# Idle TensorE products, an earlier turn of chunk 3, no ScalarE count in the first group, and folds one multiplication later

## The diff under test

Four things change. TensorE runs 16 idle products of 128 x 256 bf16 before its first multiplication. VectorE turns chunk 3 before it squares chunk 4. The first group's fourth slot is folded on TensorE and no longer counted by ScalarE. From the second group on TensorE multiplies chunk `k - 1` after the fold of step `k`, so that a fold comes one multiplication later. The bound's last reduction takes one instruction less, since the count now comes out in whole pairs of groups.

```diff
-LEAD = 2
+LEAD = 1
 WARM = 10
+FILL = 16
...
-    by_fold = [not (n % WIDES == WIDES - 1) for n in range(COUNTS)]
+    by_fold = [not (n >= WIDES and n % WIDES == WIDES - 1) for n in range(COUNTS)]
...
             for k in range(ALL):
                 g, c = divmod(k, CHUNKS)
+                if k == 4:
+                    turn(3)
                 if on_vector[k]:
                     square(k)
...
-                elif k == 2:
-                    turn(2)
-                elif k % 2 == 0 and k >= 4:
+                elif k in (2, 4):
+                    turn(k)
+                elif k % 2 == 0 and k > 4:
                     turn(k - 1)
                     turn(k)
...
+            idle = eye_sb[:, :].bitcast(BF16)
+            pe.wait_ge(h2_ready, X_STEPS)
+            for n in range(FILL):
+                T.matmul(work[:, 5, 0:2 * D], idle[:, 0:D], idle, start=True, stop=True)
             multiply(0)
...
                 if 2 <= k < CHUNKS:
                     multiply(k - 1)
-                elif CHUNKS < k < LAST + LEAD:
+                elif CHUNKS + LEAD - 1 <= k < LAST + LEAD:
                     multiply(k - LEAD)
```

More of the change, by code:

```diff
@@ L52, in build @@
     COUNTS = (GROUPS - 1) * WIDES
-    by_fold = [not (n % WIDES == WIDES - 1) for n in range(COUNTS)]
+    by_fold = [not (n >= WIDES and n % WIDES == WIDES - 1) for n in range(COUNTS)]
     fold_index = [by_fold[:n].count(True) for n in range(COUNTS + 1)]
     BY_ACT = 4 * (COUNTS - fold_index[COUNTS])
-    PER_TWO = 4 * by_fold[:2 * WIDES].count(False)
+    PER_TWO = 4 * by_fold[WIDES:3 * WIDES].count(False)
     PAIRS = (GROUPS - 1) // 2
-    assert BY_ACT > PAIRS * PER_TWO
+    assert BY_ACT == PAIRS * PER_TWO and GROUPS % 2 == 0 and all(by_fold[:WIDES])
+    assert all(by_fold[n] == by_fold[n + 2 * WIDES] for n in range(WIDES, COUNTS - 2 * WIDES))
     assert CHUNKS % 4 == 0 and GROUPS >= 4
@@ L93, in build @@
         s_count = sb("s_count", [D, BY_ACT])
-        bound = sb("bound", [D, 2 + GROUPS - 1 + PAIRS + 1])
+        bound = sb("bound", [D, 2 + GROUPS - 1 + PAIRS])
         bound_max = sb("bound_max", [D, 3])
@@ L429, in _ @@
                             AX.X, ALU.add).then_inc(bound_step, 1)
-            paired = 2 * D + PAIRS * PER_TWO
-            V.tensor_reduce(bound[:, GROUPS + 1:GROUPS + 1 + PAIRS], work[:, 4, 2 * D:paired]
+            V.tensor_reduce(bound[:, GROUPS + 1:GROUPS + 1 + PAIRS], work[:, 4, 2 * D:2 * D + BY_ACT]
                             .rearrange("p (g c) -> p g c", c=PER_TWO), AX.X, ALU.add).then_inc(bound_step, 1)
[L433 to L436, removed]
+            dve.wait_ge(bound_step, 3)
+            for t, cols in enumerate((slice(0, 2), slice(2, GROUPS + 1), slice(GROUPS + 1, GROUPS + 1 + PAIRS))):
                 V.tensor_reduce(bound_max[:, t:t + 1], bound[:, cols], AX.X, ALU.max).then_inc(bound_step, 1)
@@ L441, in _ @@
                 .then_inc(bound_step, 1)
+            dve.wait_ge(bound_step, 7)
+            V.tensor_tensor(bound_all[:, 1:2], bound_all[:, 1:2], bound_all[:, 2:3], ALU.add).then_inc(bound_step, 1)
             dve.wait_ge(bound_step, 8)
-            V.tensor_tensor(bound_all[:, 1:2], bound_all[:, 1:2], bound_all[:, 2:3], ALU.add).then_inc(bound_step, 1)
+            V.tensor_tensor(bound_all[:, 0:1], bound_all[:, 0:1], bound_all[:, 1:2], ALU.max).then_inc(bound_step, 1)
             dve.wait_ge(bound_step, 9)
-            V.tensor_tensor(bound_all[:, 0:1], bound_all[:, 0:1], bound_all[:, 1:2], ALU.max).then_inc(bound_step, 1)
-            dve.wait_ge(bound_step, 10)
             V.tensor_scalar(over_i[:, :], bound_all[:, 0:1], TOP + 0.5, None, ALU.is_gt).then_inc(flag_ready, 1)
@@ L734, in _ @@
             turn_back_half(0)
-            pe.wait_ge(bound_step, 7)
+            pe.wait_ge(bound_step, 6)
             for t in range(3):
```

## The computation

```python
sim = tanh(adj * adj)                       # adj 8192 x 8192, sparse, values in 0..1
filt = sim * (adj > 0)
new_adj = top_350_of_each_row(filt)         # rows with at most 350 positive entries stay whole
h2 = tanh(x @ W_proj + b_proj)              # x 8192 x 128
feat = relu(new_adj @ (h2 @ W_gcn) + b_gcn)
out = layernorm(x + feat)
```

## Where the time went without the edit

| | us |
|---|---|
| median of three runs (1012.49 to 1014.71) | 1012.49 |
| the profiled execution's own time | 1012.66 |
| its span | 1010.8 |
| TensorE busy | 989.2 |
| VectorE busy | 897.6 |
| ScalarE busy | 883.8 |
| GpSimd busy | 870.2 |
| mean of one turn on VectorE (L372) | 4.435 |
| mean of one square on VectorE (L365) | 4.401 |
| mean of one tanh on ScalarE (L507) | 3.610 |
| mean of one square on ScalarE (L474) | 3.602 |
| mean of one count on ScalarE (L495), four to a slot | 1.908 |

### Profiler output for the unedited kernel

The page is one execution under the profiler, slowest core; times in us unless marked ns, Lnnn a source line. Parts: engine busy times, 40 slices in busy tenths (PEclk is TensorE's granted clock), DMA queues, the critical chain, the costliest instruction groups (busy, mean ns, idle before and its releaser), DMA issues.

```text
span 1010.8 us, 9018 instructions
## 1 busy us (share of the span) xinstructions
PE 989.2 (98%) x3203; PEld 463.1 (46%) x3203; DVE 897.6 (89%) x415; ACT 883.8 (87%) x497; POOL 870.2 (86%) x1135
## 2 busy tenths in 40 slices
PE   8989799999999999999999999999999999999997
PEld 5544344444444444444444444444444444444686
DVE  0899899899999989999998999999899999989965
ACT  6769899898889979888897988889798888979994
POOL 6477999899998989999898999989899998988511
PEclk9999899999999999999999999999999999999999
DMA  9978989889898988889898888989888897988701
GB/s 318 347 238 283 307 282 307 292 293 303 278 322 268 301 299 291 292 290 319 271 301 297 288 296 291 318 266 302 302 285 300 289 317 264 305 300 287 237 6 33
DMA packets 167727, 282.56 MB, mean 280 GB/s; under 512 B 83072, under 2 KB 100096, under 8 KB 167680
## 3 DMA queue, kind: packets, MB, share of 16 engines
q0 software_dynamic: 147456, 269.03, 79.7%
q1 hardware_dynamic: 19648, 12.73, 4.2%
q10 hardware_dynamic: 576, 0.20, 0.1%
HBM read 277.17 MB, written 4.19 MB: 278 GB/s over the span
## 4 chain that ended last, share of the span: by engine, by line
PE 81%; ACT 5%; DVE 5%; issue 5%; DMA 2%; POOL 1%; SPq 0%; POOLq 0%; DVEq 0%; ACTq 0%
PE acc L662 75%; PE work L647 4%; ACT junk L485 2%; DVE t_tiles L372 2%; DVE a_tiles L365 2%; ACT t_tiles L507 1%; DMA a_tiles<-in_adj 1%; POOL a_tiles L794 1%; ACT junk L495 1%; PE acc L686 1%; PE work L686 1%; ACT a_tiles L474 1%; PE acc L701 1%; DMA g_sb<-in_x 1%; DVE a_tiles L384 0%
## 5 line engine op out<-in xcount | busy, mean ns | idle before, releaser
L662 PE MATMUL acc<-t_tiles,g_sb 128*128 128x512 f32 x1920 | 841.4, 597 | 5.3 <-ACT t_tiles L507 5.3
L794 POOL DMA_DIRECT2D a_tiles<-in_adj x1024 | 611.0, 605 | 83.9 <-PE work L647 62.3
L372 DVE STREAM_TRANSPOSE t_tiles<-a_tiles 128x4096 f32<-128x4096 f32 x128 | 566.2, 4435 | 59.3 <-PE acc L662 38.0
L662 PEld LDWEIGHTS acc<-t_tiles,g_sb 128*128 128x128 f32 x1920 | 362.9, 191 | 466.2 <-issue 459.4
L507 ACT ACTIVATE t_tiles<-t_tiles 128x4096 f32<-128x4096 f32 x128 | 462.1, 3610 | 97.0 <-DVE t_tiles L372 97.0
L365 DVE SCALAR_TENSOR_TENSOR a_tiles<-a_tiles 128x4096 f32<-128x4096 f32 x67 | 294.9, 4401 | 38.5 <-DMA a_tiles<-in_adj 38.5
L784 POOL TENSOR_SCALAR a_tiles<-a_tiles 128x4096 f32<-128x4096 f32 x59 | 213.3, 3615 | 21.1 <-DVE a_tiles L365 19.9
L474 ACT ACTIVATE a_tiles<-a_tiles 128x4096 f32<-128x4096 f32 x61 | 219.7, 3602 | 0.0
L495 ACT ACTIVATE junk<-a_tiles 128x1024 bf16<-128x1024 f32 (+1 forms) x60 | 114.5, 1908 | 2.3
L647 PE MATMUL work<-a_tiles,fold_bf 128*32 128x512 bf16 x720 | 49.9, 396 | 5.1 <-issue 5.1
L686 PE MATMUL acc<-t_tiles,g_sb 128*128 128x256 f32 x112 | 33.8, 384 | 2.2 <-ACT t_tiles L507 2.2
(11 more groups left out here) (75 smaller groups left out, 204.8 us busy)
## 6 DMA issues: line engine op xcount, KB each, us to landing
a_tiles<-in_adj POOLq DMA_DIRECT2D x1024, 256.0 KB, 5.5
x_sb<-in_x SPq DMA_DIRECT2D x16, 256.0 KB, 8.6
out_dram<-o_sb SPq DMA_DIRECT2D x15, 256.0 KB, 5.3
g_sb<-in_x SPq DMA_DIRECT2D x3, 1024.0 KB, 10.4
g_sb<-in_x SPq DMA_DIRECT2D x4, 256.0 KB, 3.8
out_dram<-o_sb SPq DMA_DIRECT2D x2, 128.0 KB, 1.8
eye_sb<-in_eye ACTq DMA_DIRECT2D x1, 64.0 KB, 3.2
junk<-in_L_gnn_W_proj ACTq DMA_DIRECT2D x1, 64.0 KB, 3.5
```

The costliest lines, as they stand in the source:

```text
L372: V.transpose(t_tiles[:, k % T_RING, :].rearrange("p (b i r) -> p i b r", i=STRIPS, r=32), a_chunk(k).rearrange("p i (b r) -> p i b r", r= ...
L662: ins = T.matmul(acc[:, g % 2, :], g_sb[:, c, b, :], t_tiles[:, k % T_RING, b * GROUP:(b + 1) * GROUP], start=(c == 0 and b == 0), stop=(c ...
L794: pool.dma_start(dst, src).then_inc(a_loaded[n % A_RING], 16)
```

## Timing with the edit

The edit hardly moved the run time (-0.3%).

The changed kernel takes 1009.59 us (median of seven runs, 1008.75 to 1011.06) against 1012.49 us (also of seven, 1011.96 to 1014.71); the ratio is 0.997, with a 95% interval from 0.9959 to 0.9981.

A forecast was written before the change was run, and what follows sets the result against it. The prediction took TensorE to bound the kernel up to the last group, which hangs on ScalarE. A first-group gain of 8.9 us less 5.8 us given back made -3.1 us: 1009.4 us, range 1005.0 to 1015.0.

The forecast's parts named there:

- the slide: From the second group on: loads, cuts, squares, turns and tanh come about 5.8 us later against TensorE, delaying ScalarE's final unbroken work.
- -8.9 + 5.8 = -3.1 us: Whole kernel: TensorE's first-group saving of 8.9 us, less 5.8 us given back at the end, leaves 3.1 us saved.
- The 6.9 us by which a load follows its later fold: From the second group on: a slot is folded 6.9 us later, and the GpSimd load waiting on that fold follows.
- The mis-sized term: First group: TensorE gains 8 to 10 us, entered as 8.9 us; multiplication 8 ends near 117 instead of 125.6 us.
- a stop of some 2 us before multiplication 5: First group: chunks 5 and later are turned hardly sooner, so TensorE stops some 2 us, perhaps with 1.7 us slow restart.
- The third stop: First group: TensorE's stop of 5.08 us at 103 us goes once ScalarE's count of 7.6 us is dropped.
- The first stop: First group: the idle products fill TensorE's stop of 2.41 us.
- that slow start: First group: after its 2.41 us stop, TensorE's first multiplication ran about 1.7 us long, taking 8.67 us.
- The way to the other side: TensorE stops in each of 14 groups, tenths of a microsecond up to one, about 1020 us in all; slower given 0.20.
- The lead of the tanh over TensorE: From the second group on: it still suffices despite later folds, by about 2 us at the tightest, after the counts.

## Afterwards

### Why the prediction came out near, and which of its steps missed

**Main cause.** The change gains 9.6 us in the first group and loses 5.8 us shortly before the last. Until then TensorE sets the time: the changed kernel ended its ninth multiplication of a chunk (multiplication 8) at 115.9 instead of 125.5 us and stayed dense from there to 900 us. At the end ScalarE sets it, where it counts every chunk of the last group: from its tanh of chunk 117, in the last group but one, to the end of the span there are 104.6 us in both kernels, and 104.6 us, within 0.1 us, in three variants of them too. A later fold frees its slot later, the load follows, and loads, squares, turns and that tanh slid by 5.8 us against TensorE (from 1.5 us before the end of multiplication 114 to 4.2 us behind it). That the later folds cause the slide is shown by experiment. With all of the change but the later folds the kernel took 1005.5 us, with all of it 1009.59 us, and with the later folds alone 1014.15 us, against 1012.49 to 1012.98 us of the kernel before; the slide was absent in the first of these and 6.0 us in the third. With later folds in the first half and earlier ones in the second, in 1005.66 us, the slide was gone at the end. The groups in between pay nothing; only where the folds stand ahead of the last group counts.

**How the 9.6 us divide.** With everything but the later folds multiplication 8 ended at 117.4 us, 8.1 us sooner than before. How much of that the earlier turn of chunk 3 brings, and how much the missing count, no run separates.

**The sum.** The prediction took -8.9 + 5.8 = -3.1 us and said 1009.4 us; the medians differ by 2.9 us, the profiled spans by 3.8 us. The 6.9 us by which a load follows its later fold were 6.9 us in the trace (9.6 us gained, 2.7 us left), and the slide of 5.8 us was 5.8 us. The prediction did not say why the slide should be smaller than 6.9 us; in the trace it is because a turn on VectorE, which had waited 1.04 us for TensorE, no longer waits. In two other kernels with later folds up to the end the slide was 6.0 and 6.5 us. The mechanism was thus right, but that the medians come within 0.2 us of the forecast is luck: the gain in the first group was 0.7 us larger than forecast, and seven runs of the changed kernel spread over 2.3 us. The 2.9 us are 0.29%, close to the border between the two outcomes, over and within 0.3%, to which the prediction gave 0.48 and 0.32.

**The mis-sized term.** The gain of the first group was 9.6 us, not 8.9. The prediction expected a stop of some 2 us before multiplication 5, "perhaps with its 1.7 us" of slow start. The stop was 1.52 us, and the multiplication behind it took 7.13 us, full speed. Stops of 0.66, 0.72 and 0.17 us, which the prediction did not count, stand in front of it.

**The third stop had a second remedy.** The third stop, 5.08 us, stood before the fold of chunks 8 and 9. The prediction wrote: "Without ScalarE's count (7.6 us) the third goes." It went, but not by that alone. With the whole change but the later folds, 1.33 us of it stayed, as multiplication 7 still stood behind a fold that waited for the square of chunk 9. With the count kept and only the folds later, it shrank from 5.08 to 0.42 us, as multiplication 7 then stands ahead of that fold. The prediction gave the later folds no credit in the first group; they are worth 1.5 us there beside the rest of the change (multiplication 8 ends at 117.4 without them, at 115.9 with them), and 5.7 us alone.

**The first stop.** The first stop, 2.41 us, stood before the first multiplication of a chunk, which then took 8.67 us. The prediction counted that slow start among what goes, and the idle products as what fills the stop. They fill it: 0.66 us are left. But with the idle products left out of the changed kernel, in one execution of 1011.56 us, TensorE stood still 2.45 us and then took 7.11 us, and multiplication 8 ended only 0.3 us later. With the later folds alone it stood still 2.40 us there and took 7.13 us, and what it saved by that was waited away: multiplication 3 began at 72.61 us against 72.39 before, after a longer stop (3.72 against 2.88 us). The length of the stop alone thus does not settle whether a slow start follows: one trace showed it, two did not. The windows from 42 to 46 us (busy us of TensorE, granted clock, DMA share and GB/s), in the kernel before, with the idle products left out, and with the later folds alone:

```profile
42.00:46.00 4.00, 4.00 (x6) 0.61 1.06 338
```

```profile
42.00:46.00 4.00, 3.44 (x8) 1.00 1.07 337
```

```profile
42.00:46.00 4.00, 3.76 (x9) 1.00 1.07 338
```

In the kernel before, the granted clock was at the lower of its two levels, 1.2 instead of 2.4 GHz, for most of this window (a mean of 0.61 of full); in the two others it stayed at the upper. The Trainium skill says in "TensorE: Matmul & The Clock Gate", section "What's actually happening", that the window by which the clock is set runs freely and doesn't start with the kernel, so that the point of change varies; one slow start after three such stops is in line with that, though no trace here shows that window itself. What the idle products are worth on average is left open.

**The way to the other side** did not come. The prediction's strongest rival was that with later folds ScalarE's tanh would come too late for TensorE, which would then stop in each of 14 groups, for some 1020 us in all. The lead of the tanh over TensorE was to be about 2 us at its tightest, after the counts. In the changed kernel a tanh there, in the middle of the work, ended at 568.04 + 3.60 = 571.6 us, and its multiplication, the last of the four that begin at 552.47 us, started at 573.2: a lead of 1.6 us. The rows:

```profile
568.04 3.60 ACT L508 ACTIVATE t_tiles<-t_tiles 128x4096 f32<-128x4096 f32 x1
...
552.47 27.73 PE L663 MATMUL acc<-t_tiles,g_sb 128*128 128x512 f32 x64
```

So the lead was smaller than forecast, but it sufficed. At the end, where ScalarE's counts of the last group stand ahead too, it ran out, and TensorE stopped before chunk 119, the last of the last group but one, and before chunk 122 in the last:

```profile
929.17 7.13 PE L663 MATMUL acc<-t_tiles,g_sb 128*128 128x512 f32 x16 [1.68 <-ACT t_tiles L508]
...
955.13 0.70 PE L687 MATMUL acc<-t_tiles,g_sb 128*128 128x256 f32 x2 [3.90 <-ACT t_tiles L508]
```

That cost nothing: ScalarE, not TensorE, sets the end there, and its 104.6 us stayed the same.

### What to carry to other kernels

A gain on the engine that is dense is only kept if the stage that ends the kernel starts sooner too: before moving an instruction that frees a buffer, follow the buffer to the next load and on to the engine that binds last. The Trainium skill says in "Perfetto Trace Analysis", section "Optimization Strategy", that the most contended engine can change from one regime of a kernel to the next; the traces here agree, with TensorE dense from 116 to 900 us and ScalarE without a stop from 902 to 985 us, though by the shares of the span TensorE had 98% and ScalarE 87%. When several parts of a change act together, run the change without the part that costs: here the change without its later folds, at 1005.5 us, was 4.1 us faster than the whole.

### What the runs showed of the hardware

Stops of TensorE of 2.40, 2.41 and 2.45 us at the same place in three kernels were followed by multiplications of 7.13, 8.67 and 7.11 us. In the first group stops of 2.88, 3.72 and 5.08 us were followed by slow work each time (8.83 and 9.94 us for a multiplication; after the third 1.90 instead of 1.09 us for a fold and 15.69 instead of 14.00 us for two multiplications), and one of 1.99 us, in the middle of another kernel, as well (15.70 us for two multiplications). A stop of 2.44 us near the end of the kernel without idle products was not (7.13 us). So a slow start, 1.5 to 2.8 us in these rows, is a risk that one trace can't price. Seven runs of the changed kernel spread over 2.3 us, and in one execution a last store that took 3.6 us to land instead of 2.1 lengthened the span; differences of one or two microseconds between single executions can't be read as effects here.
